# Scores ahead of P·V as steps of their own, and f32 statistics in the first LayerNorm, in an eight-core attention and FFN layer

**Profiler page.** One profiled execution on the slowest core, in us unless ns is written; L12 is line 12 of the kernel. 1 busy time (PEld: TensorE's weight loads), 2 busy tenths in 40 slices (PEclk: granted clock), 3 DMA queues, 4 the chain that ended last, 5 costly groups with the idle time before them and its releaser, 6 DMA issues. The chain is left out here.

```text
span 2284.3 us, 24644 instructions; the slowest of 8 cores (2273.9 to 2284.3 us)
## 1 busy us (share of the span) xinstructions
PE 1797.3 (79%) x8992; PEld 686.4 (30%) x8992; DVE 686.0 (30%) x792; ACT 942.1 (41%) x1174; POOL 93.9 (4%) x181
## 2 busy tenths in 40 slices
PE   1378787897887897887897887866559999599993
PEld 1243221252221252221252221222124443244440
DVE  1204154215143214143314143324522211512115
ACT  0024756834746735746735746713311111211103
POOL 3100000000000000000000000010011100011000
PEclk9689797989897998887997987877779999799996
DMA  8711000001000001000000000062035520244101
GB/s 144 117 29 19 1 1 10 1 1 19 1 1 10 1 1 19 1 10 0 1 1 1 1 1 0 1 105 42 1 56 80 81 43 0 80 81 80 19 1 74
DMA packets 30803, 64.64 MB, mean 28 GB/s; under 512 B 3808, under 2 KB 3936, under 8 KB 30048
## 3 DMA queue, kind: packets, MB, share of 16 engines
q0 software_dynamic: 25376, 52.44, 14.4%
q1 hardware_dynamic: 5312, 10.63, 1.4%
HBM read 107.10 MB, written 8.39 MB: 51 GB/s over the span
## 5 line engine op out<-in xcount | busy, mean ns | idle before, releaser
L428 ACT ACTIVATE PT<-pp 128x1024 bf16<-128x1024 f32 x640 | 641.6, 1023 | 353.7 <-PE pp L414 349.7
L439 DVE TENSOR_TENSOR PT<-PT,masks_sb 128x1024 bf16<-128x1024 bf16 x256 | 313.7, 1226 | 553.7 <-ACT PT L428 553.7
L395 PE MATMUL pso<-PT,V 128*64 128x512 bf16 x640 | 278.1, 435 | 179.6 <-DVE PT L439 91.8
L410 PE MATMUL pp<-Q2T,K2T 64*128 64x512 bf16 x640 | 275.5, 435 | 46.2 <-ACT PT L428 38.1
L398 PE MATMUL pso<-PT,V 128*64 128x512 bf16 x640 | 289.5, 452 | 0.0
L414 PE MATMUL pp<-Q2T,K2T 64*128 64x512 bf16 x640 | 276.3, 436 | 0.0
L404 PE MATMUL psd<-PT,onescol 128*1 128x512 bf16 x640 | 270.7, 423 | 0.0
L402 PE MATMUL psd<-PT,onescol 128*1 128x512 bf16 x640 | 270.4, 422 | 0.0
L395 PEld LDWEIGHTS pso<-PT,V 128*64 128x64 bf16 x640 | 70.7, 110 | 378.4 <-issue 378.4
L296 PE MATMUL pp<-wv_sb,xT 128*128 128x256 bf16 x1024 | 141.3, 284 | 13.7 <-DMA wv_sb<-wv 13.7
L410 PEld LDWEIGHTS pp<-Q2T,K2T 64*128 64x128 bf16 x640 | 59.4, 95 | 223.9 <-issue 223.9
(11 more groups left out here) (103 smaller groups left out, 1750.3 us busy)
## 6 DMA issues: line engine op xcount, KB each, us to landing
wgb<-wg POOLq DMA_DIRECT2D x48, 256.0 KB, 6.1
wub<-wu POOLq DMA_DIRECT2D x48, 256.0 KB, 6.9
stg<-x POOLq DMA_DIRECT2D x32, 256.0 KB, 15.6
y<-y SPq DMA_DIRECT2D x4, 2048.0 KB, 6.9
wd_sb<-wd POOLq DMA_DIRECT2D x4, 1536.0 KB, 11.7
stg<-xq POOLq DMA_DIRECT2D x16, 256.0 KB, 11.8
masks_sb<-mk SPq DMA_DIRECT2D x1, 2048.0 KB, 11.8
wq_sb<-wq POOLq DMA_DIRECT2D x8, 256.0 KB, 4.6
```

What stands on the lines that cost most here:

```text
L395: e.matmul(ps_o[opar][0:64, :], V2[:, pk, ppar * 128:ppar * 128 + 64], PT[:, gpv, 0:512], start=first, stop=last)
L410: e.matmul(pp[par][:, 0:512], K2T[0:64, kc * 128:(kc + 1) * 128], Q2T[0:64, t * 512:(t + 1) * 512], start=True, stop=True)
L428: pool_cons.append(st('act', lambda e, par=par, gpt=gpt: e.activation(PT[:, gpt, :], pp[par][:], AF.Exp, scale=SCALE), waits=exp_waits, in ...
L439: msnap = st('dve', lambda e, gpt=gpt, t=t, rel=rel: e.tensor_mul(PT[:, gpt, :].rearrange("p (h q) -> p h q", h=2), PT[:, gpt, :].rearrang ...
```

**Old kernel.**

- time, median of 3 runs: 2286.49 us (2284.38 to 2287.64)
- the profiled execution's own time: 2285.92 us
- its span on the slowest core: 2284.3 us (all cores 2273.9 to 2284.3)
- mean granted TensorE clock of that core: 0.863
- TensorE busy (span share): 1797.3 us (79%)
- ScalarE busy: 942.1 us (41%)
- VectorE busy: 686.0 us (30%)
- exp, ScalarE, 640 times, mean of one: 1023 ns, 353.7 us idle before them
- mask product, VectorE, 256 times, mean of one: 1226 ns
- output projection with first LayerNorm: from 1510 to about 1663 us

**Computes.**

```python
def attn(x, Wq, bq, Wk, bk, Wv, bv, Wo, bo):      # x [4, 4096, 1024], 16 heads of 64
    Q = jnp.einsum('bse,hed->bhsd', x, Wq) + bq[None, :, None, :]
    K = jnp.einsum('bse,hed->bhsd', x, Wk) + bk[None, :, None, :]
    V = jnp.einsum('bse,hed->bhsd', x, Wv) + bv[None, :, None, :]
    scores = jnp.where(causal, jnp.einsum('bhsd,bhtd->bhst', Q, K) / sqrt(64), -inf)
    o = jnp.einsum('bhst,bhtd->bhsd', softmax(scores), V)
    return merge_heads(o) @ Wo + bo

x = layernorm(x + attn(x, ...))
x = layernorm(x + ffn(x))       # silu(x @ wg.T) * (x @ wu.T) @ wd.T, hidden 3072
```

**Modification.** In attention the fused TensorE step is split in two, each with waits of its own. The scores of chunk j come first and wait for their PSUM buffer (and for K and Q); P·V of chunk j-2 follows and waits for its exp or mask product. In the first LayerNorm the statistics matmuls take y1 itself, in f32, with a column of f32 ones, and the squares are kept in f32 too; the bf16 copy of y1 on ScalarE is gone, and a y1 buffer is free once the statistics matmuls have read it.

```diff
--- before.py
+++ after.py
@@ -364,62 +364,22 @@
             for j in range(nmax + 3):
                 for (t, nkc) in streams:
                     opar = t % 2
-                    pk = j - 2
-                    do_s = j < nkc
-                    do_pv = 0 <= pk < nkc
-                    if not (do_s or do_pv):
-                        continue
-                    waits = []
-                    if do_pv:
-                        waits.append(pv_ready[(t, pk)])
-                        if pk == 0:
-                            waits += [('s_dve_on', last_on[opar]),
-                                      ('s_dve_rs', last_rs[opar])]
-                    if do_s:
+                    if j < nkc:
                         kc = j
                         par = u % 2
                         gpt = g % NSLOT
-                        waits += [(f's_plc{u % 2}', u // 2)] + kq_ready
-
-                    if do_pv:
-                        mk.c['s_pe_pv'] += 1
-                        pv_done[(t, pk)] = mk.c['s_pe_pv']
-                    pvsem = mk.sem('s_pe_pv')
-
-                    def fused(e, t=t, nkc=nkc, pk=pk, do_s=do_s, do_pv=do_pv,
-                              kc=j, par=u % 2, gpt=g % NSLOT, opar=opar, ppar=ppar,
-                              gpv=(slot_of[(t, pk)] if do_pv else 0), pvsem=pvsem):
-                        inst = None
-                        if do_pv:
-                            first, last = pk == 0, pk == nkc - 1
-                            e.matmul(ps_o[opar][0:64, :],
-                                     V2[:, pk, ppar * 128:ppar * 128 + 64],
-                                     PT[:, gpv, 0:512], start=first, stop=last)
-                            e.matmul(ps_o[opar][64:128, :],
-                                     V2[:, pk, ppar * 128 + 64:ppar * 128 + 128],
-                                     PT[:, gpv, 512:1024], start=first, stop=last,
-                                     tile_position=(0, 64), skip_group_check=True)
-                            e.matmul(ps_den[opar][0:1, :], onescol[:],
-                                     PT[:, gpv, 0:512], start=first, stop=last)
-                            inst = e.matmul(ps_den[opar][64:65, :], onescol[:],
-                                            PT[:, gpv, 512:1024], start=first,
-                                            stop=last, tile_position=(0, 64),
-                                            skip_group_check=True)
-                            inst.then_inc(pvsem, 1)
-                        if do_s:
+
+                        def smm(e, kc=kc, t=t, par=par):
                             e.matmul(pp[par][:, 0:512],
                                      K2T[0:64, kc * 128:(kc + 1) * 128],
                                      Q2T[0:64, t * 512:(t + 1) * 512],
                                      start=True, stop=True)
-                            inst = e.matmul(pp[par][:, 512:1024],
+                            return e.matmul(pp[par][:, 512:1024],
                                             K2T[64:128, kc * 128:(kc + 1) * 128],
                                             Q2T[64:128, t * 512:(t + 1) * 512],
-                                            start=True, stop=True,
-                                            tile_position=(64, 0))
-                        return inst
-
-                    if do_s:
-                        user_done.append(st('pe', fused, waits=waits,
+                                            start=True, stop=True, tile_position=(64, 0))
+                        user_done.append(st('pe', smm,
+                                            waits=[(f's_plc{u % 2}', u // 2)] + kq_ready,
                                             inc=('s_pe_user', 1)))
                         exp_waits = [('s_pe_user', user_done[u])]
                         n_exp = len(exp_list)
@@ -444,8 +404,31 @@
                             pv_ready[(t, kc)] = ('s_mskd', msnap)
                         else:
                             pv_ready[(t, kc)] = es
-                    else:
-                        st('pe', fused, waits=waits)
+
+                    pk = j - 2
+                    if pk < 0 or pk >= nkc:
+                        continue
+                    pv_waits = [pv_ready[(t, pk)]]
+                    if pk == 0:
+                        pv_waits += [('s_dve_on', last_on[opar]),
+                                     ('s_dve_rs', last_rs[opar])]
+
+                    def pvmm(e, kc=pk, opar=opar, gpt=slot_of[(t, pk)], ppar=ppar,
+                             nkc=nkc):
+                        first, last = kc == 0, kc == nkc - 1
+                        e.matmul(ps_o[opar][0:64, :],
+                                 V2[:, kc, ppar * 128:ppar * 128 + 64],
+                                 PT[:, gpt, 0:512], start=first, stop=last)
+                        e.matmul(ps_o[opar][64:128, :],
+                                 V2[:, kc, ppar * 128 + 64:ppar * 128 + 128],
+                                 PT[:, gpt, 512:1024], start=first, stop=last,
+                                 tile_position=(0, 64), skip_group_check=True)
+                        e.matmul(ps_den[opar][0:1, :], onescol[:], PT[:, gpt, 0:512],
+                                 start=first, stop=last)
+                        return e.matmul(ps_den[opar][64:65, :], onescol[:],
+                                        PT[:, gpt, 512:1024], start=first, stop=last,
+                                        tile_position=(0, 64), skip_group_check=True)
+                    pv_done[(t, pk)] = st('pe', pvmm, waits=pv_waits, inc=('s_pe_pv', 1))
 
                 if j == 1:
                     emit_norm_tail()
@@ -495,8 +478,7 @@
     s_p2 = ExitStack()
     wo_sb = s_p2.enter_context(nc.sbuf_tensor('wo_sb', [128, NEC, NPAIR, 128], BF16))
     y1 = s_p2.enter_context(nc.sbuf_tensor('y1', [128, 2, NEC, 512], F32))
-    yb_sb = s_p2.enter_context(nc.sbuf_tensor('yb_sb', [128, 2, 512], BF16))
-    sq_sb = s_p2.enter_context(nc.sbuf_tensor('sq_sb', [128, 2, 512], BF16))
+    sq_sb = s_p2.enter_context(nc.sbuf_tensor('sq_sb', [128, 2, 512], F32))
     tmp_sb = s_p2.enter_context(nc.sbuf_tensor('tmp_sb', [128, 512], F32))
     po = [s_p2.enter_context(nc.psum_tensor(f'po{i}', [128, 512], F32)) for i in range(4)]
     pbc = [s_p2.enter_context(nc.psum_tensor(f'pbc{i}', [128, 512], F32)) for i in range(2)]
@@ -518,7 +500,7 @@
     st('pool', lambda e: e.nop(), waits=[('s_ldw2', wo_total)])
 
     evacs = {}
-    y1_free = [0, 0]
+    y1_free = [('s_pe2st', 0), ('s_pe2st', 0)]
     for qt in range(5):
       qp = qt % 2
       if qt < 4:
@@ -539,7 +521,7 @@
                 e.scalar_tensor_tensor(
                     y1[:, qp, ec, :], po[par][:], bo_sb[:, ec:ec + 1],
                     xqT[:, ec, qt * 512:(qt + 1) * 512], ALU.add, ALU.add),
-                waits=[('s_pe2', wo_user[par]), ('s_act2', y1_free[qp])],
+                waits=[('s_pe2', wo_user[par]), y1_free[qp]],
                 inc=('s_dve2', 1))
             po_free[par] = ('s_dve2', evacs[(qt, ec)])
 
@@ -553,24 +535,21 @@
         lp = lq % 2
         for ec in range(NEC):
             par = ec % 2
-            st('act', lambda e, ec=ec, par=par, lp=lp: e.activation(
-                yb_sb[:, par, :], y1[:, lp, ec, :], AF.Copy),
+            asnap = st('act', lambda e, ec=ec, par=par, lp=lp: e.activation(
+                sq_sb[:, par, :], y1[:, lp, ec, :], AF.Square),
                 waits=[('s_dve2', evacs[(lq, ec)]), ('s_pe2st', yb_free[par])],
                 inc=('s_act2', 1))
-            asnap = st('act', lambda e, ec=ec, par=par, lp=lp: e.activation(
-                sq_sb[:, par, :], y1[:, lp, ec, :], AF.Square),
-                inc=('s_act2', 1))
-
-            def stmm(e, ec=ec, par=par):
-                e.matmul(pstat_s[:], onescol[:], yb_sb[:, par, :],
+
+            def stmm(e, ec=ec, par=par, lp=lp):
+                e.matmul(pstat_s[:], onesrf[:, 0:1], y1[:, lp, ec, :],
                          start=(ec == 0), stop=(ec == NEC - 1))
-                return e.matmul(pstat_q[:], onescol[:], sq_sb[:, par, :],
+                return e.matmul(pstat_q[:], onesrf[:, 0:1], sq_sb[:, par, :],
                                 start=(ec == 0), stop=(ec == NEC - 1))
             w = [('s_act2', asnap)]
             if ec == 0:
                 w.append(('s_chnd', rows_chn_p))
             yb_free[par] = st('pe', stmm, waits=w, inc=('s_pe2st', 1))
-        y1_free[lp] = mk.c['s_act2']
+        y1_free[lp] = ('s_pe2st', mk.c['s_pe2st'])
 
         c1 = st('dve', lambda e: e.tensor_scalar(mrow[:, 0, :], pstat_s[:], 1.0 / EMB,
                                                  None, ALU.mult),
```

**Effect.** Change in run time: -7.4%.

The kernel after takes 2117.53 us (median), the one before 2287.32 us beside it: ratio 0.9258, 95% interval 0.9247 to 0.9269, so 169.8 us less. Some executions of either kernel are slower (up to 2316.53 us after, 2390.46 before), with the cores of one die or both at a lower granted clock; the ratio compares the others.

A forecast was written before the change was run, and what follows sets the result against it. The prediction took attention to be bound by ScalarE and TensorE waiting for each other in turn, with scores behind P·V. Its sum was 2286 - 135 (attention) + 33 (first LayerNorm) = 2184 us, range 2145 to 2232.

The forecast's parts named there:

- the step that took 20 us off for pipeline ends and half-clock stretches: Attention: 20 us taken off the gains for pipeline ends and stretches that stay at half clock, leaving 135 us gained.
- the masked term: Attention, only the longer tile left, every unit masked: 128 units from about 2.0 to 1.4 us give 75 us.
- the both-open term: Attention, both query tiles open: ScalarE back to back at about 1.00 us a unit; 0.18 x 450 = 80 us.
- the step that kept the last tile at the half clock: First LayerNorm: the last tile starts at the half clock, so its f32 statistics cost 15 us more.
- The both-open cause: Attention, both query tiles open: the scores ScalarE waits for stand in line behind P·V; a unit takes 1.18 us.
- The limit there: Attention, both query tiles open, after the change: ScalarE runs back to back at about 1.00 us a unit.
- The price of the f32 statistics: First LayerNorm: f32 statistics cost 6 us more for each of three tiles, 15 for the last; 33 us.
- The forecast of a slower end: Attention: if TensorE at half clock holds the units, the reorder gives nothing, about 2320 us; slower had chance 0.04.

**Why the gain was larger than predicted.**

**The main cause.** The gain is that of the new TensorE step in attention: that part alone took 2095.67 us against 2284.43, 188.8 us less. Before, one wait covered both halves of a step, P·V of an old unit and scores of a new one, and P·V stood first. That cost in two ways. With both query tiles open, P·V was held back until the scores' PSUM buffer was free, so ScalarE waited for P·V and the scores together (353.7 us idle before its exps, now 190.4). In the masked stretches, where one tile is left and every unit has a mask product, the scores stood behind a P·V that waits for the mask product two units back. A unit with both tiles open took 1.17 us at the full clock and takes 0.97; a masked unit alone took 2.01 us and takes 1.33 (257.6 and 169.9 us over 128 units).

**Where the forecast failed.** It missed by 66 us: 54 in attention (135 us forecast, 189.4 on core 7) and 12 in the first LayerNorm. In attention the order was right as a cure, but the step that took 20 us off for pipeline ends and half-clock stretches was wrong, the masked term and the both-open term were too small by 12.7 and 9.7 us, and the time between passes was left out (11.0 us). These four make 53.4 of the 54.4 us. In the LayerNorm the step that kept the last tile at the half clock was wrong (15 us forecast, 2.6 measured).

**The both-open cause was given as half of what it is.** The prediction said that the scores stand in line behind P·V. Kept ahead of the scores, but with waits of its own, P·V cost that stretch nothing: 0.97 us a unit, and 2188.57 us for the kernel. Scores first with the joint wait kept did as well there (0.97), and the kernel took 2131.51. So what set 1.17 us was the joint wait together with the order, and either half of the change removes it. The profile before shows 198 waits of P·V for an exp, 66.3 us; the exp that P·V itself reads was four units old, and these waits vanish with the joint wait.

**The limit there was named wrongly too.** The prediction had ScalarE run back to back at about 1.00 us a unit. TensorE sets the pace, at 0.969 us a unit: it shows no wait between units, an exp starts 0.156 us after its scores end, and ScalarE starts exps 0.90 us apart where it has a backlog. So with both tiles open neither the order nor the waits have more to give; less TensorE work a unit might, which was not tried.

**The size of that term** was 80 us, as 0.18 us times 450 units at the full clock. Measured it is 0.204 us (1.171 to 0.967) times the 393 intervals at the full clock after, 80 us again: that the product came out is luck, as its two factors missed in opposite directions. All intervals with both tiles open fell by 89.7 us (650.7 to 560.9); the other 9.7 come from the units that are at the half clock after.

**The deduction of 20 us for pipeline ends and stretches at half clock was the largest single error in attention.** Half-clock stretches, at the starts of the passes, are there before and after. The 80 us had been counted over the units at the full clock alone, so these stretches were left out once already, and then taken off again. They did not lose either. After, 103 intervals instead of 79 began at the half clock, but one took 1.76 us where it had taken 2.06, and the sum of both changes is a gain.

**The masked stretch was right in its mechanism, short in size**: 75 us forecast, 87.7 measured. A unit was put at 1.4 us, and came at 1.33. P·V waits for the mask two units back and the next scores stand behind it, so one turn of scores, exp, mask product and P·V now serves three units and takes 3.69 us. With the scores first but the waits joint it serves two units, and a unit took 1.59 us. The clock did hold there: before, 43 of 128 such intervals began at the half clock (1.2 GHz), and in every kernel with the scores first none did; with P·V first and waits split it fell in 48, where TensorE sat idle for the mask. The fall was not avoided, though: after the change it comes behind the masked stretch, at the start of the next pass, and lasts shorter (17 us in place of 34 in the last pair of heads). The Trainium skill, page "TensorE: Matmul & The Clock Gate", section "A second HAM failure mode: psum-queue depth-cycling", tells of another kernel in which short idle times between groups of matmuls, from cycling through PSUM banks, make the clock swing between its two levels and cost throughput. The masked stretches with P·V first show the same with waits for the mask, none longer than 1.15 us (clock 0.50). The clock itself is the smaller part of the gain: masked intervals that began at the full clock fell too, from 1.91 to 1.33 us, and that difference over 128 units is 74 of the 87.7 us.

**Left out of the sum**: the stretches between the exps of one pass and those of the next, projections among them, shrank from 359.7 to 348.7 us, 11.0 us. Between a long pass and the next pair's first one, where no V is projected, they are 28.8 us before, 28.8 to 29.3 with P·V first and split waits, and 27.2 after. That goes with the clock, which in the kernels with P·V first is already low there; no run shows it by itself.

**The price of the f32 statistics was put too high**: 33 us forecast, 20.8 measured with them alone. Three tiles cost 6.1 us each, as forecast (from the first statistics matmul to the broadcast 12.6 or 12.8 us before, 18.8 or 18.9 after). The mis-sized term is the last tile, 15 us forecast, 2.6 measured (18.1 to 20.7). It does start at the half clock, as forecast, but leaves it after the first step: two f32 matmuls of about 1.7 us each, then 0.86 each. By the first step's 3.37 us the other seven would have taken 23.6 us; they took 12.1. That difference of 11.5 us is nearly all of the miss. Why the clock rose is not shown by a run; TensorE ran that tile without a gap, where before it waited 0.35 us for ScalarE ahead of every second step and the clock stayed at 0.50.

That the last tile cost 2.6 and not 6.1 us has another reason. VectorE of core 7 shows it, before and then after: the last products of the third tile's normalization and the first statistics row of the fourth (start, duration, idle before).

```profile
1646.65 0.69 DVE L608 TENSOR_TENSOR o_allT<-tmp_sb,pbc 128x512 bf16<-128x512 f32 x1
1647.44 0.68 DVE L575 TENSOR_SCALAR mrow<-pstat_s 1x512 f32<-1x512 f32 x1
```

```profile
1473.75 0.69 DVE L587 TENSOR_TENSOR o_allT<-tmp_sb,pbc 128x512 bf16<-128x512 f32 x1
1477.18 0.68 DVE L554 TENSOR_SCALAR mrow<-pstat_s 1x512 f32<-1x512 f32 x1 [2.73 <-PE pstat_q L546]
```

Before, the statistics had been ready about 4 us before VectorE was free for them (the last of their matmuls started at 1642.87), so about 4 of the 6.4 us by which they grew were hidden. The Trainium skill, page "FP8 and Floating Point Precision", section "TensorE Precision Notes", gives four passes for a true FP32 matmul; the trace agrees, with 0.86 us against about 0.215 between bf16 matmuls of the same 512 columns. The bf16 copy that the change removes from ScalarE gave nothing back in the first three tiles, where TensorE alone now sets the step.

**The forecast of a slower end**, 2320 us if TensorE at half clock held the units, did not come: most units ran at the full clock before, and TensorE waited in them (1.17 us a unit where it needs 0.97). The mean granted clock of core 7 rose from 0.863 to 0.905.

Not tried: whether a warmer clock at the start of the longer pass would give more, and what the removal of the bf16 copy is worth by itself.

**What to carry to other kernels.**

A step that waits once for everything that its two halves need makes each half wait for the other's resources, and the profile then books the wait to whichever instruction comes first; check whether the releaser named is what that instruction reads. Splitting the waits and moving the half that the other engine waits for to the front are two cures that overlap (here 95.9 and 152.9 us alone, 188.8 together), so test them apart before saying which one acted. Two engines that are both shown as fully busy are not both the limit: look which one starts as soon as the other has ended. When a loss is left out of a gain by counting only the good units, do not subtract it again; and before pricing slower work, look whether the next user was ready to take the result, and whether the clock stays where it is at the start.

**What the runs showed of the hardware.**

- Exps of 128x1024 from PSUM start as little as 0.90 us apart, though the profile gives one a duration of 1.02 us; busy time alone makes ScalarE look full at one every 0.969 us.
- At the full clock two 512-column bf16 matmuls on different halves of the array start within 0.01 us of each other, and three such pairs (scores, P·V, row sums) take 0.969 us a unit, 0.31 to 0.33 a pair; single ones follow each other every 0.215 us.
- TensorE's granted clock held at 1.00 in masked stretches that took 1.33 and 1.59 us a unit, and fell to 0.50 in those of about 1.9 us, for the same matmuls in each unit. Mean clock of core 7: 0.863 before, 0.862 with split waits and P·V first, 0.897 with the scores first and joint waits, 0.900 with both.
- In the last LayerNorm tile the clock rose from its lower level after the first step of two f32 matmuls (1461.35 to 1464.72 us), where with the bf16 ones and waits between them it stayed at 0.50 over the whole tile.
